# Each norm placed in the stage ahead of it, and a scan fed by identity products

### What is the reference?

```python
def _layernorm(x): return (x - mean(x)) * rsqrt(var(x) + EPS)        # over the 128 features
x = x + 0.5 * _L0_ffn_ref(_layernorm(x), ...)       # ternary W, bias, gelu, ternary W, bias
x = x + _L0_attn_ref(_layernorm(x), ...)
x = x + 0.5 * _L0_ffn_ref(_layernorm(x), ...)
x = x + 0.5 * _L1_ffn_ref(_layernorm(x), ...)       # top-1 of 8 experts
x = x + _L1_attn_ref(_layernorm(x), ...)            # two causal attentions, 16 heads of 8
x = x + 0.5 * _L1_ffn_ref(_layernorm(x), ...)
x = x + 0.5 * _L2_ffn_ref(_layernorm(x), ...)       # root-mean-square norms inside
x = x + _L2_attn_ref(_layernorm(x), ...)            # 16 heads of 64, distance bias
x = x + 0.5 * _L2_ffn_ref(_layernorm(x), ...)
x = x + 0.5 * _L3_ffn_ref(_layernorm(x), ...)       # soft slots, 16 experts
x = x + _L3_attn_ref(_layernorm(x), ...)            # decaying convolution
x = x + 0.5 * _L3_ffn_ref(_layernorm(x), ...)

def _L0_attn_ref(x, ...):                           # the scan mixer
    q, k, v = x @ Wq, x @ Wk, x @ Wv                # 16 heads of 8
    g = sigmoid(x @ Wf + bf)
    for t in range(seq):                            # state: heads x 8 x 8
        state = state * g[t][..., None] + v[t][..., None] * k[t][..., None, :]
        out[t] = einsum('bhij,bhj->bhi', state, q[t])
    return (layernorm(out) * gamma + beta) * silu(x @ Wg) @ Wout
```

### What was edited?

A class NextNorm holds the steps of a norm for groups of four tiles. Eleven norm stages go; the stage that updates X now takes the statistics of a group right behind the sum that completes it, lets GpSimd make the factors, scales, transposes and copies to xnT. The norm of the input and the norm of the mixer's result stay as stages. In the stages of the feed-forward layer with bias (twice), the two ternary layers with inner norms, the gate, both expert layers, the output projection, the head loop (its statistics of the first batch are taken during the heads of the second), the resonant mixer and the soft expert layer, the calls are placed at fixed points of the loops. In the scan, the loop over batches is unrolled; k and q are projected once for a batch in float32 and split into two float32r parts, and TensorE repeats the wanted rows for each step by single-pass products with a selection matrix made from the identity; the products of the second batch are made in steps 2 to 5 of the first. The slot directions of the second ternary layer use one PSUM bank instead of two.

```diff
+class NextNorm:
+    def __init__(self, C, S, X, xn, xnT, banks, again=None, columns=None):
+        self.C, self.X, self.xn, self.xnT, self.banks, self.again, self.columns = C, X, xn, xnT, banks, again, columns
+        self.stats, self.moments = S.sb("n_stats", [P, NT, 6]), S.sb("n_moments", [P, NT, 2])
+        self.spread, self.roots = S.sb("n_spread", [P, NCH, 2, TPC]), S.sb("n_roots", [P, NCH, 2, TPC])
+        self.factor = S.sb("n_factor", [P, NCH, TPC])
+        self.counted, self.measured, self.spread_ok = S.sem("n_counted"), S.sem("n_measured"), S.sem("n_spread_ok")
+        self.rooted, self.joined, self.scaled = S.sem("n_rooted"), S.sem("n_joined"), S.sem("n_scaled")
+        self.normed, self.turned, self.stored = S.sem("n_normed"), S.sem("n_turned"), S.sem("n_stored")
+    def count(self, dve, n):
+        ins = dve.bn_stats(self.stats[:, n, :], self.X[:, n, :])
+        if n % TPC == TPC - 1:
+            ins.then_inc(self.counted, 1)
+    def sum_up(self, dve, g):
+        dve.wait_ge(self.counted, g + 1)
+        for n in range(g * TPC, (g + 1) * TPC):
+            ins = dve.bn_aggr(self.moments[:, n, :], self.stats[:, n, :])
+        ins.then_inc(self.measured, 1)
+    def count_group(self, dve, g):
+        for n in range(g * TPC, (g + 1) * TPC):
+            self.count(dve, n)
+        self.sum_up(dve, g)
+    def factors(self, pool, g):
+        variance = self.moments[:, g * TPC:(g + 1) * TPC, 1]
+        pool.wait_ge(self.measured, g + 1)
+        if self.again == "rms":
+            pool.tensor_copy(self.spread[:, g, 0, :], variance).then_inc(self.spread_ok, 1)
+            pool.tensor_scalar(self.spread[:, g, 1, :], variance, LN_EPS, None, ALU.add).then_inc(self.spread_ok, 1)
+            pool.wait_ge(self.spread_ok, 2 * g + 2)
+            pool.tensor_tensor(self.roots[:, g, :, :].rearrange("p a t -> p (a t)"),
+                               self.spread[:, g, :, :].rearrange("p a t -> p (a t)"), self.C.half[:, 0:2 * TPC], ALU.pow
+                               ).then_inc(self.rooted, 1)
+        else:
+            grow, add = (1.0 + LN_EPS, LN_EPS * LN_EPS) if self.again == "layer" else (1.0, LN_EPS)
+            pool.tensor_scalar(self.spread[:, g, 0, :], variance, grow, add, ALU.mult, ALU.add).then_inc(self.spread_ok, 1)
+            pool.wait_ge(self.spread_ok, g + 1)
+            pool.tensor_tensor(self.factor[:, g, :], self.spread[:, g, 0, :], self.C.neg_half[:, 0:TPC], ALU.pow
+                               ).then_inc(self.scaled, 1)
+    def apply(self, dve, n):
+        g, k = n // TPC, n % TPC
+        if k == 0:
+            if self.again == "rms":
+                dve.wait_ge(self.rooted, g + 1)
+                dve.scalar_tensor_tensor(out=self.factor[:, g, :], in0=self.roots[:, g, 1, :], scalar=RMS_EPS,
+                                         in1=self.roots[:, g, 0, :], op0=ALU.mult, op1=ALU.add).then_inc(self.joined, 1)
+                dve.wait_ge(self.joined, g + 1)
+                dve.reciprocal(self.factor[:, g, :], self.factor[:, g, :]).then_inc(self.scaled, 1)
+            dve.wait_ge(self.scaled, g + 1)
+        ins = dve.tensor_scalar(self.xn[:, n, :], self.X[:, n, :], self.moments[:, n, 0:1], self.factor[:, g, k:k + 1],
+                                ALU.subtract, ALU.mult)
+        if k == TPC - 1:
+            ins.then_inc(self.normed, 1)
+    def apply_group(self, dve, g):
+        for n in range(g * TPC, (g + 1) * TPC):
+            self.apply(dve, n)
+    def turn(self, pe, g):
+        wait(pe, self.normed, g + 1)
+        wait(pe, self.stored, g + 1 - len(self.banks))
+        for k in range(TPC):
+            mm = pe.transpose(self.banks[g % len(self.banks)][:, k * P:(k + 1) * P], self.xn[:, g * TPC + k, :], self.C.ident[:, :])
+        mm.then_inc(self.turned, 1)
+    def store(self, act, g):
+        act.wait_ge(self.turned, g + 1)
+        at, bank = slice(g * CH, (g + 1) * CH), self.banks[g % len(self.banks)]
+        if self.columns is None:
+            act.copy(self.xnT[:, at], bank).then_inc(self.stored, 1)
+        else:
+            act.activation(self.xnT[:, at], bank, ACT.Identity, bias=self.columns[:, 1:2], scale=self.columns[:, 0:1]
+                           ).then_inc(self.stored, 1)
...
@@ -333,7 +415,7 @@
                     mm.then_inc(turned_ok, 1)
         added = S.sem("added")
+        p_norm = S.ps("p_norm", [P, 2, CH])
+        norm = NextNorm(C, S, X, xn, xnT, [p_norm[:, k, :] for k in range(2)])
         with nc.Block() as block:
+            @block.gpsimd
+            def _(pool):
+                for g in range(NCH):
+                    norm.factors(pool, g)
...
@@ -388,7 +477,11 @@
                     mm.then_inc(down_ready, 1)
                     if c:
                         turn(c - 1)
+                    if c == NCH - 1:
+                        norm.turn(pe, 0)
                 turn(NCH - 1)
+                for g in range(1, NCH):
+                    norm.turn(pe, g)
             @block.scalar
             def _(act):
@@ -409,6 +502,8 @@
                         act.copy(hidden[c % 2][0][:, m, :], whole[:, m, :]).then_inc(high_done, 1)
                     if c + 2 < NCH:
                         split(c + 2)
+                for g in range(NCH):
+                    norm.store(act, g)
             @block.vector
             def _(dve):
@@ -433,15 +528,23 @@
                                           ALU.subtract).then_inc(low_done, 1)
                     if c + 2 < NCH:
                         split(c + 2)
+                    if c >= 2:
+                        norm.apply_group(dve, c - 2)
                     wait(dve, down_ready, c + 1)
                     wait(dve, turned_ok, c - 1)
                     dve.tensor_scalar(outT[c % 2][:, :], p_down[:, :], b2, None, ALU.add).then_inc(out_copied, 1)
                     if c:
                         add(c - 1)
+                        wait(dve, added, c)
+                        norm.count_group(dve, c - 1)
                 add(NCH - 1)
-def ffn_rms(nc, C, name, X, xnT, up, down, fetch=None, make_aside=None):
+                wait(dve, added, NCH)
+                norm.count_group(dve, NCH - 1)
+                for g in (NCH - 2, NCH - 1):
+                    norm.apply_group(dve, g)
+def ffn_rms(nc, C, name, X, xn, xnT, up, down, fetch=None, make_aside=None, again=None, columns=None):
...
@@ -572,9 +688,18 @@
                         split(n // TPC + 2)
                     if n % TPC == 2 and n > TPC:
                         add(n // TPC - 1)
+                    if n % TPC == 3 and n > TPC:
+                        wait(dve, added, n // TPC)
+                        norm.count_group(dve, n // TPC - 1)
+                    if n % TPC == 1 and n > 2 * TPC:
+                        norm.apply_group(dve, n // TPC - 2)
                     if aside is not None:
                         aside.vector(dve, n)
                 add(G - 1)
+                wait(dve, added, G)
+                norm.count_group(dve, G - 1)
+                for g in (G - 2, G - 1):
+                    norm.apply_group(dve, g)
...
+def scan_over_tokens(nc, C, S, G, E, W, bf, xnT, mixed):
+    STEPS_OF = BATCH * HD
+    EXTRA = {2: "v", 3: "f", 4: "k", 5: "q"}
+    pick = S.sb("pick", [P, HD, D], F32R)
+    vT = [S.sb(f"vT{b}", [P, SEQ]) for b in range(BATCH)]
+    gT = [S.sb(f"gT{b}", [P, SEQ]) for b in range(BATCH)]
+    kT = [[S.sb(f"kT{b}_{part}", [P, SEQ], F32R) for part in ("high", "low")] for b in range(BATCH)]
+    qT = [[S.sb(f"qT{b}_{part}", [P, SEQ], F32R) for part in ("high", "low")] for b in range(BATCH)]
+    scratch = ([E.W1T[:, e:e + 2, :].rearrange("p e f -> p (e f)") for e in range(0, NEXP, 2)]
+               + [E.W2T[:, e:e + 2, :, :].rearrange("p e m d -> p (e m d)") for e in range(0, NEXP, 2)])
+    sq, state = scratch[0:2], scratch[2]
+    vk = scratch[3]
...
+            def repeat(dst, j, parts):
+                for c in range(SEQ // CH):
+                    for x in range(2):
+                        mm = pe.matmul(dst[:, c * CH:(c + 1) * CH], pick[:, j, :], parts[x][:, c * CH:(c + 1) * CH],
+                                       start=(x == 0), stop=(x == 1))
+                return mm
+            def k_of(s):
+                b, j = s // HD, s % HD
+                free_bank(("K", s))
+                wait(pe, low_done, 2 * b + 1)
+                repeat(p_k[USE["K", s] % 2], j, kT[b]).then_inc(k_ready, 1)
+            def q_of(s):
+                b, j = s // HD, s % HD
+                wait(pe, g_stored, 1)
+                wait(pe, low_done, 2 * b + 2)
+                wait(pe, sq_done, s)
+                repeat(p_q, j, qT[b]).then_inc(q_ready, 1)
+            pe.wait_ge(G.loaded, 16 * 9)
+            for entry in RAW[:3]:
+                raw(entry)
+            pe.wait_ge(pick_ready, 1)
+            k_of(0)
+            raw(RAW[3])
+            q_of(0)
+            for s in range(STEPS_OF):
+                b, j = s // HD, s % HD
```

(135 more changed lines are left out.)

260 lines of the change are left out of this document (151 added, 109 removed).

### Where does the old version spend its time?

One profiled execution on the slowest core, in us unless ns is written; L12 is line 12 of the kernel. 1 busy time (PEld: TensorE's weight loads), 2 busy tenths in 40 slices (PEclk: granted clock), 3 DMA queues, 4 the chain that ended last, 5 costly groups with the idle time before them and its releaser, 6 DMA issues. The chain is left out here.

```text
span 2386.0 us, 38830 instructions
## 1 busy us (share of the span) xinstructions
PE 2032.1 (85%) x13821; PEld 1332.8 (56%) x13821; DVE 1580.3 (66%) x3142; ACT 1303.4 (55%) x2476; POOL 476.7 (20%) x507
## 2 busy tenths in 40 slices
PE   5785573799999983779999999999999977996998
PEld 3453371333333323755666666666666656885888
DVE  6775545888888832457777777777777766456545
ACT  4113342377777771446666666666666645442543
POOL 2001333222211213433222222222222212001000
PEclk8896786699999995879999999999999988997999
DMA  7000023011111101100000000000000013000000
GB/s 175 1 0 1 18 70 118 24 34 36 29 29 29 28 2 44 44 17 3 7 5 6 6 6 7 5 6 5 7 6 5 3 32 93 1 1 1 1 1 19
DMA packets 74056, 55.24 MB, mean 23 GB/s; under 512 B 24559, under 2 KB 65583, under 8 KB 73743
## 3 DMA queue, kind: packets, MB, share of 16 engines
q1 hardware_dynamic: 71374, 47.65, 7.5%
q0 software_dynamic: 2496, 5.13, 0.6%
HBM read 37.51 MB, written 13.93 MB: 22 GB/s over the span
## 5 line engine op out<-in xcount | busy, mean ns | idle before, releaser
L1940 DVE CUSTOM_DVE_ANT_0 mix_h_weights<-mix_h_p_s,mix_h_bias 128x1024 f32<-128x1024 f32 x256 | 312.9, 1222 | 230.3 <-PE mix_h_p_s L1777 180.1
L1473 ACT ACTIVATE mix_a_e<-mix_a_p_e 128x512 f32<-128x512 f32 (+3 forms) x768 | 328.2, 498 | 124.9 <-PE mix_a_p_e L1425 119.2
L1889 ACT ACTIVATE mix_h_weights<-mix_h_weights,mix_h_neg_max 128x1024 f32<-128x1024 f32 x256 | 294.7, 1151 | 89.2 <-DVE mix_h_neg_max L1940 88.8
L1777 PE MATMUL mix_h_p_s<-mix_h_k,mix_h_q 128*128 128x512 f32 x1024 | 331.9, 446 | 2.9 <-POOL mix_h_k L1727 2.9
L1501 DVE TENSOR_REDUCE mix_a_part_max<-mix_a_p_s 128x2 f32<-128x1024 f32 (+1 forms) x256 | 282.7, 1153 | 23.9 <-PE mix_a_p_s L1401 15.1
L1777 PEld LDWEIGHTS mix_h_p_s<-mix_h_k,mix_h_q 128*128 128x128 f32 x1024 | 180.2, 189 | 152.5 <-issue 129.4
L1788 PE MATMUL mix_h_p_t<-ident,mix_h_weights 128*128 128x128 f32 x2048 | 265.3, 272 | 0.0
L1788 PEld LDWEIGHTS mix_h_p_t<-ident,mix_h_weights 128*128 128x128 f32 x2048 | 239.4, 141 | 35.3 <-issue 0.8
L1805 PE MATMUL mix_h_p_y<-mix_h_turned,mix_h_V 128*64 128x512 f32 x1024 | 247.7, 605 | 0.0
L1881 ACT COPY mix_h_turned<-mix_h_p_t 128x512 f32<-128x512 f32 x256 | 150.0, 586 | 169.4 <-PE mix_h_p_t L1788 167.8
L1425 PE MATMUL mix_a_p_e<-mix_qs,mix_ks 50*128 50x512 bf16 (+3 forms) x768 | 186.1, 331 | 15.4 <-ACT mix_a_e L1473 10.7
(11 more groups left out here) (567 smaller groups left out, 3568.1 us busy)
## 6 DMA issues: line engine op xcount, KB each, us to landing
ffn_raw<-in_L_ffn_W_dram SPq DMA_DIRECT2D x8, 512.0 KB, 6.6
mix_qs<-mix_q SPq DMA_DIRECT2D x32, 96.0 KB
mix_ks<-mix_k SPq DMA_DIRECT2D x32, 96.0 KB
mix_qs<-mix_q SPq DMA_DIRECT2D x32, 64.0 KB
mix_ks<-mix_k SPq DMA_DIRECT2D x32, 64.0 KB
ffn_wo<-in_L_attn_Wo_dram SPq DMA_DIRECT2D x64, 32.0 KB, 2.0
ffn_wg<-in_L_ffn_Wg_dram SPq DMA_DIRECT2D x4, 512.0 KB, 7.7
ffn_wu<-in_L_ffn_Wu_dram SPq DMA_DIRECT2D x4, 512.0 KB, 7.2
```

The lines of the kernel that those rows point to most:

```text
L1473: act.activation(e[:, (m * NG + n) % 3, j % 2 * 2 + j // 2, 0:w], p_e[at % 3][:, 0:w], ACT.Exp).then_inc(e_done, 1)
L1777: mm = pe.matmul(slot[:, keys], q1[u % 2][:, queries], k[u % 2][:, keys], start=(part == 0), stop=stop, skip_group_check=True)
L1889: act.activation(weights[g % 3][:, :], weights[g % 3][:, :], ACT.Exp, bias=neg_max[:, g % 4:g % 4 + 1], scale=-1.0, accum_out=sums[u % 2][ ...
L1940: dve.tensor_tensor_reduce(weights[g % 3][:, :], p_s[t % 2][:, :], bias[u % 2][:, at:at + SEQ], 1.0, 3.0e38, ALU.add, ALU.min, neg_max[:, ...
```

### How fast was the old version?

| | |
|---|---|
| time, median of 3 | 2395.14 us (2387.44 to 2395.66) |
| profiled execution | 2387.82 us |
| its span in the trace | 2386.0 us |
| TensorE clock granted, mean | 0.919 of full speed |
| busy: PE / DVE / ACT / POOL | 2032.1 / 1580.3 / 1303.4 / 476.7 us |
| first start of the statistics of each norm stage | 22.4, 61.9, 214.1, 253.2, 360.0, 900.5, 1009.5, 1060.2, 1947.1, 1998.1, 2178.0, 2199.9 us |
| scan, first to last vector work | 83.25 to 174.0 us |

### What was predicted before the run?

No single engine was taken to bound the kernel where the change acts: each norm is a short chain between two barriers. 55 - 5 + 4 + 12 = 66 us, from 2395 to about 2329 us, between 2306 and 2352.

### Faster or slower?

The kernel now needs 1.6% less time.

The changed kernel takes 2352.59 us (median of 4, 2349.94 to 2354.28) against 2391.29 us for the kernel before on the same occasions (2386.45 to 2395.66): a ratio of 0.9838, with a 95% interval of 0.9811 to 0.9865. That is 38.7 us less. The profiled executions have spans of 2386.0 and 2352.5 us, so the traces have 33.5 us of it to explain.

A forecast was written before the change was run, and what follows sets the result against it.

The forecast's parts named there:

- What comes back behind the last sum: Behind each host's last sum: of 12.1 us about 7.0 remain, so about 5.0 us come back per norm, 55 for eleven.
- What the hosts pay for the work they take in: In the first feed-forward layers, VectorE's added work, about 2.3 us per group, lies on the chain; 5 us off for both.
- Waits on DMA in the expert stages hide more: In the expert stages waits on DMA, and the head loop, hide more than two groups' work; 4 us added.
- The scan: Single-pass products let VectorE set the pace, 6 us; no idle between batches, less the split's cost, 6 us; sum 12 us.
- The way to end slower: Moved work lengthens every host stage in full, 73 us; TensorE's waits for transposes add 8; ends at 2410 us; slower 0.02.

### Why was the prediction wrong?

The forecast was 2329 us, from 2306 to 2352; the kernel took 2352.59 us. The direction was right and the sum was off, because one term of it was far too small. The forecast gain of 66 us was 59 us behind the last sums, less 5 in the hosts (the stages that took in a norm), and 12 in the scan. The traces show 65.0, less 37.9, and 8.5, and three terms that were in no sum: 4.4 us lost in an attention that the change does not touch, 2.8 gained in the two slot-expert stages, 0.5 lost elsewhere; 33.5 us in all between the two profiled executions. That the time fell only 0.6 us outside the range says little for the sum: the forecast took 33 us too little off for the hosts, and 6 us too little was expected back behind the last sums, which hides a part of it.

- **What comes back behind the last sum: right.** The step said that of the 12.1 us between a last sum and the next stage about 7 remain, 5 us back for each of eleven norms and 4 more where waits hide work, 59 us. In the first feed-forward stage 12.1 became 6.4 us, and these eleven stretches together gave 65 us; the 4 us had another reason than the one given, as the third point says.
- **What the hosts pay for the work they take in: this step failed.** The forecast took 5 us off, for the two feed-forward stages with bias, and nothing for the other nine. The stretches from a host's first work to its last sum grew by 37.9 us in total, 5.5 of them in those two. The error was to count the norm's work as hidden wherever another group was still to come. The main cause of the lost gain is that in several hosts the sums arrive faster than VectorE can norm a group of four tiles, so the moved work pushes the next sum back. In both expert stages, the output projection and the resonant mixer, the four sums lay within 14.35 us in all; with 0.87 us of statistics, 0.38 us of aggregates and 1.1 us of scaling behind each, they take 35.63 us, and VectorE is busy for 33.78 of them. With three of four statistics and scalings left out in the first three groups of every norm, those four stretches took 24.53 us and the kernel 2332.82 us, 19.8 us less; the eleven stretches up to the last sum were 18.6 us shorter. With all statistics and scalings issued behind the last sum in nine of the eleven hosts, the nine stretches up to the last sum took 354.9 us instead of 389.7, as in the kernel before (355.0). With only the norm's transposes issued late they fell by 2 us, so it is VectorE's part that stretches them.
- **"Waits on DMA in the expert stages hide more": wrong.** The prediction added 4 us because it took waits for transfers, and the head loop, to hide more than two groups' work. In the first expert stage of the kernel before, the four sums that follow the transfers lay within 3.6 us. The long wait (5.85 us) lies ahead of the first sum, when there is nothing to norm yet; the stretch up to the last sum grew by 7.1 and 6.7 us in the two expert stages. In the first of them 2.3 us of that arose ahead of the first sum, 2.0 of them in 32 products at a lower granted clock, below. The head loop lost 2.9 us up to its last sum and got 7.5 back behind it.
- **A part that was in no term: the wait for the factor.** In the two ternary layers VectorE waited 5.0 and 4.2 us for GpSimd in front of the scaling, with the copies that TensorE needs behind it. With the scaling issued two tiles later, the wait in the first fell to 0.4 us and the stretches up to the last sum by 3.1 and 1.5 us.
- **The scan: right in kind, 8.5 us instead of 12.** The step said that products through the identity let VectorE set the pace, and that the idle time between the batches goes. VectorE does set the pace now, at 4.71 us a step instead of 5.22, and the gap of 8.2 us between the batches is gone; from its first work to the first work behind it the scan fell from 104.7 to 96.2 us. Unforeseen were 2.3 us in which VectorE waits in the first step for the repeated q, whose split stands behind the first scan, and 2.0 us in three waits for k, two of them (1.16 and 0.56 us) behind products made for the second batch. With the new scan alone the kernel took 2383.23 us against 2394.40, and its scan 96.8 us.
- **The way to end slower** named the right mechanism, all of the first three groups' work landing in the hosts, 73 us. About half of that came. Its second part, 8 us of TensorE waiting for the norm's transposes, did not show: with these issued behind the last product the kernel took 1.4 us less, with overlapping intervals. Its 2410 us also counts the 5 us for the feed-forward stages twice; from 2395, less 71, plus 73 and 8, it is 2405.

What stays open: of the 37.9 us, 21.3 are measured between the sums of the two expert stages, the output projection and the resonant mixer, and about 4.6 as waiting in order in the ternary layers; 2.3 lie ahead of the first sum of the first expert stage. The rest, in the two feed-forward layers with bias, the head loop and what is left of the ternary layers, less the gate's 1.5 us of gain, was not taken apart host by host. Single hosts can't be read finely: stages of unchanged code moved by 0.9 to 2.1 us between the profiled executions, of which there is one for each kernel.

### What carries over to other kernels?

Work moved into an earlier stage is only hidden where its engine has idle time between the events that release it; read the spacing of those events, not the engine's busy share over the stage. Here a group of four tiles costs 2.35 us of VectorE, and in both expert stages, the output projection and the resonant mixer the sums came about 1 us apart. In these four the stretches behind the last sum gave back 23.1 us and those up to it took 23.7, so the move earned nothing; all of its gain, 27.7 us, came in the other seven. In an engine with an in-order queue, put an instruction that depends on a slow helper behind the ones that others wait for.

### What did the runs show of the hardware?

The same code took different times with the clock that TensorE was granted. The runs of one kernel show it: of nine runs of the kernel before, the three with a mean granted clock of 0.919 to 0.921 took 2386.83 to 2388.89 us, and the six with 0.914 to 0.917 took 2394.04 to 2396.36 us. With the new scan alone it was 2374.78 us at 0.926 and 2387.14 us at 0.910. The second layer's attention, untouched by the diff, in windows of the changed kernel and of the run that norms one tile in four of the first three groups:

```profile
402.14:876.59 474.45, 428.83 (x4240) 152.55 (x4240) 372.49 (x468) 340.74 (x801) 97.19 (x148) 0.94 0.09 26
```

```profile
398.81:868.80 469.99, 423.74 (x4240) 152.51 (x4240) 372.19 (x468) 340.51 (x801) 96.88 (x148) 0.95 0.09 26
```

With equal work on all engines, it took 474.45 and 469.99 us, at a mean granted clock of 0.94 and 0.95. Two windows of 30 us, each ending 0.9 us ahead of the first product of the stage behind the attention, in the kernel before and in the changed one:

```profile
860.00:890.00 30.00, 23.03 (x168) 6.25 (x164) 1.65 (x6) 21.27 (x51) 5.93 (x12) 0.91 0.00 1
```

```profile
845.70:875.70 30.00, 24.24 (x148) 5.57 (x140) 1.65 (x6) 18.07 (x44) 4.68 (x9) 0.73 0.00 1
```

TensorE was granted 0.91 of full speed in the one and 0.73 in the other, of the levels 0.5 (1.2 GHz) and 1.0 (2.4 GHz). In the runs with the new scan alone, and with the norm's transposes behind the last product, the attention took 473.8 and 474.3 us; with all statistics and scalings behind the last sum, 469.2. So its 4.4 us do not come with the moved norms. There is one profiled execution of each kernel, and whole runs of one kernel differ by more than 4.4 us, so the difference may be one of runs and not of kernels. The Trainium skill says in "TensorE: Matmul & The Clock Gate", Part 1 on the clock gate, that the number of products run at the lower clock varies between runs of one kernel; the times of single runs here, which spread over 9 us for the kernel before, would fit that.

The start of the first expert stage shows the same: 32 small products took 4.93 us in the kernel before, where the clock had come up behind the norm's 16 transposes, and 6.96 us at 0.50 in the changed one. Of the kernel before, then of the changed one:

```profile
258.60:263.20 4.60, 4.29 (x16) 2.87 (x16) 3.31 (x13) 1.76 (x4) 1.21 (x1) 0.50 0.00 0
...
264.50:269.50 5.00, 4.93 (x32) 4.87 (x32) 0.00 (x0) 2.18 (x4) 0.16 (x1) 0.73 0.01 3
```

```profile
243.40:250.40 7.00, 6.96 (x32) 6.90 (x32) 0.00 (x0) 2.17 (x4) 0.16 (x1) 0.50 0.00 0
```

That the changed kernel spreads its transposes out is not the reason. With the new scan alone, the same 16 transposes stood in one piece ahead of the same products, and the clock stayed at 0.50:

```profile
250.60:255.20 4.60, 4.28 (x16) 2.86 (x16) 3.26 (x13) 1.82 (x4) 1.16 (x1) 0.50 0.00 0
...
256.50:263.50 7.00, 6.96 (x32) 6.86 (x32) 0.00 (x1) 2.15 (x4) 0.13 (x1) 0.50 0.00 1
```

In the kernel before itself, the products of the second expert stage took 6.97 us behind such a piece. What decided between 4.93 and 6.96 us is open.
